# Both self attentions of a perceiver stack: queries and keys stacked in two halves of the token axis, and a choice mask that goes through memory once

### What does this kernel compute?

```python
def _L0_attn_ref(x, wq, w_down, wk_up, wv_up, wo):      # x = _layernorm(stream)
    q = (x @ wq).reshape(B, T, H, D)
    lat = x @ w_down                                    # 64 latents
    k = (lat @ wk_up).reshape(B, T, H, D)
    v = (lat @ wv_up).reshape(B, T, H, D)
    q = _apply_rope(q, cos, sin)
    k = _apply_rope(k, cos, sin)
    scores = jnp.einsum('bqhd,bkhd->bhqk', q, k) * scale
    pages = jnp.arange(T) // PAGE_SIZE
    allowed = pages[None, :] <= pages[:, None]
    scores = jnp.where(allowed[None, None], scores, jnp.finfo(scores.dtype).min)
    attn = jax.nn.softmax(scores, axis=-1)
    return jnp.einsum('bhqk,bkhd->bqhd', attn, v).reshape(B, T, E) @ wo

def _L1_attn_ref(x, Wq, bq, Wk, bk, Wv, bv, Wo, bo, Ws1, bs1, Ws2, bs2):
    q, k, v = ...                                       # projections with biases
    imp = jax.nn.sigmoid(jax.nn.relu(x @ Ws1 + bs1) @ Ws2 + bs2)[..., 0]
    _, idx = jax.lax.top_k(imp, K)                      # K = 16 of 64 tokens of each item
    sel = jnp.zeros((Bx, Sx), bool).at[jnp.arange(Bx)[:, None], idx].set(True)
    m2 = sel[:, :, None] | sel[:, None, :]
    masked = jnp.where(m2[:, None, :, :], scores, -jnp.inf)
    w = jax.nn.softmax(masked, axis=-1)
    return jnp.einsum('bhqk,bkhd->bqhd', w, v).transpose(0, 2, 1, 3).reshape(Bx, Sx, Dx) @ Wo + bo
```

### What does the change do?

Queries and keys are stacked by halves of the token axis (1024 tokens), each with its own semaphore, and the pairs 0 to 7 wait for half one alone. The number of stacking DMAs doubles and each has half the bytes. The rotary chunks are interleaved as q0, q1, k0, k1, q2, q3, k2, k3; for the last four VectorE makes the high part instead of ScalarE, and GpSimd makes the rests of k2 and k3 between its first query builds. In the second self attention the first two chunks of queries and keys are projected ahead of and between the matmuls of the choice, and the mask is written once to memory (CHOSEN) and read back by four DMAs instead of spread by sixteen. ScalarE loads the table of the exponential at the start of each self attention.

```diff
-        def split_halves(role, eng, call, done, stacked, kind, by_act=()):
+        def split_halves(role, eng, call, done, stacked, kind, h, by_act=()):
+            stacked_s = sem(f"halves_{kind}{h}")
+            cols = slice(h * 1024, (h + 1) * 1024)
...
-                eng.wait_ge(done[0], done[1] + NC - 1)
+                eng.wait_ge(*done)
...
+                        eng.dma_start(stacked[row:row + 32, g, cols], pair).then_inc(stacked_s, 16)
+                        eng.dma_start(stacked[row + 34:row + 50, g, cols], parts[c0:c0 + 16, order[2], cols]).then_inc(stacked_s, 16)
...
         def self_attention(...):
+            mask_rows = (sem("mask_rows"), 16 * (4 + 4 * past))
...
             def pe_maxima(p):
+                if p == pairs // 2:
+                    eng.wait_ge(*k_stacked[1])
...
             if role == "act":
+                nc.scalar.activation(WARM[:, :], epst[:, :], ACT.Exp)
...
             if role == "pool":
+                eng.wait_ge(*q_stacked[0])
                 eng.wait_ge(*mask_rows)
                 for p in range(pairs):
+                    if p == pairs // 2:
+                        eng.wait_ge(*q_stacked[1])
                     pool_queries(p)
+                    if between:
+                        between(p)
...
+        def rotary(role, eng, kind, c, srcT, ready):
+            at = c // 2 * 4 + c % 2 + (2 if kind == "k" else 0)
+            lo, hi = lo_bank(at % 4), hi_bank(at % 4)
...
+                if at >= 4:
+                    eng.wait_ge(s["rot"], at + 1)
+                    nc.vector.tensor_copy(ck(parts[:, 0, :], c), ck(sums, c)).then_inc(s["hi_late"], 1)
+            if role == "act" and at < 4:
...
         def choice_stage(role, eng, ready):
+            queries((0, 1))
+            # ws1 matmuls and Relu of the four chunks
+            keys((0, 1))
+            # Sigmoid table load, ws2 matmuls, Sigmoid; the DMA of its rows is issued by ScalarE
+            if role == "pe":
+                queries((2, 3), (lo, 2 * NC + 2))
+                keys((2, 3), (lo, 2 * NC + 4))
+            # VectorE: the top 16, then queries((2, 3)) and keys((2, 3))
...
+            def masks_out():
+                if role == "sp":
+                    eng.wait_ge(s["not"], 2)
+                    eng.dma_start(CHOSEN.rearrange("k (b q) -> b k q", b=B), NSB[:, :, :]).then_inc(s["spread"], 16)
+            def mask_dmas():
+                if role == "sp":
+                    eng.wait_ge(s["spread"], 16)
+                    for k in range(2):
+                        for row in (HALF, 64 + HALF):
+                            eng.dma_start((KSA, QS)[k][row:row + 1, :, :],
+                                          CHOSEN[k:k + 1, :].unsqueeze(1).broadcast_to([1, 4, N])).then_inc(sem("mask_rows"), 16)
+            q_stacked[0] = split_halves(role, eng, 1, (lo, 2 * NC + 2), QS, "q", 0)
+            masks_out()
+            k_stacked[0] = split_halves(role, eng, 1, (lo, 2 * NC + 4), KSA, "k", 0, (0, 1))
+            mask_dmas()
+            q_stacked[1] = split_halves(role, eng, 1, (lo, 2 * NC + 6), QS, "q", 1)
+            k_stacked[1] = split_halves(role, eng, 1, (lo, 2 * NC + 8), KSA, "k", 1)
...
         def program(role, eng):      # first self attention
+            turn("q", 0)
+            latents(role, eng, 0, s)
+            latents(role, eng, 1, s)
+            turn("q", 1)
+            turn("k", 0)
+            latents(role, eng, 2, s)
+            latents(role, eng, 3, s)
+            turn("k", 1)
+            turn("q", 2)
+            turn("q", 3)
+            if role != "pool":
+                turn("k", 2)
+                turn("k", 3)
+            for h in range(2):
+                q_stacked[h] = split_halves(role, eng, 0, (rot_lo, 4 * h + 2), QS, "q", h)
+                k_stacked[h] = split_halves(role, eng, 0, (rot_lo, 4 * h + 4), KSA, "k", h, () if h else (0, 1, 2))
+            self_attention(role, eng, SA0, q_stacked, k_stacked, C, (sem("rot_rot"), 2 * NC),
+                           lambda p: turn("k", p + 2) if p < 2 else None)
```

More of the change, by code:

```diff
@@ L206, in bass_perceiver_kernel @@
     ROUTED = nc.dram_tensor("routed", (E, N), F32, kind="Internal").ap()
+    CHOSEN = nc.dram_tensor("chosen", (2, N), BF16, kind="Internal").ap()
     ctx = ExitStack()
@@ L406, in split_rows @@
             return stacked_s, (call + 1) * 12 * 16
-        def split_halves(role, eng, call, done, stacked, kind, by_act=()):
-            stacked_s = sem(f"halves_{kind}")
+        def split_halves(role, eng, call, done, stacked, kind, h, by_act=()):
+            stacked_s = sem(f"halves_{kind}{h}")
+            cols = slice(h * 1024, (h + 1) * 1024)
             parts, order = (HLQ, (0, 0, 1)) if kind == "q" else (HL, (0, 1, 0))
             if role == "sp" or role == "act" and by_act:
-                eng.wait_ge(done[0], done[1] + NC - 1)
+                eng.wait_ge(*done)
                 for g in by_act if role == "act" else [g for g in range(4) if g not in by_act]:
-                    for h in range(2):
-                        row, c0 = 64 * h, 32 * g + 16 * h
+                    for half in range(2):
+                        row, c0 = 64 * half, 32 * g + 16 * half
                         if kind == "q":
-                            pair = parts[c0:c0 + 16, 0:1, :].broadcast_to([16, 2, N])
+                            pair = parts[c0:c0 + 16, 0:1, cols].broadcast_to([16, 2, 1024])
                         else:
-                            pair = parts[c0:c0 + 16, :, :]
-                        eng.dma_start(stacked[row:row + 32, g, :], pair).then_inc(stacked_s, 16)
-                        eng.dma_start(stacked[row + 34:row + 50, g, :], parts[c0:c0 + 16, order[2], :]).then_inc(stacked_s, 16)
+                            pair = parts[c0:c0 + 16, :, cols]
+                        eng.dma_start(stacked[row:row + 32, g, cols], pair).then_inc(stacked_s, 16)
+                        eng.dma_start(stacked[row + 34:row + 50, g, cols], parts[c0:c0 + 16, order[2], cols]).then_inc(stacked_s, 16)
             return stacked_s, (call + 1) * 16 * 16
@@ L436, in stack_queries, with project_split @@
                         eng.dma_start(QS[row + 34:row + 50, g, cols], HLQ[c0:c0 + 16, 1, cols]).then_inc(sem(name), 16)
-        def project_split(role, eng, call, weights, bname, ready, parts, bank=lo_bank, chunks=range(NC)):
+        def project_split(role, eng, call, weights, bname, ready, parts, bank=lo_bank, chunks=range(NC), at=None, free=None):
             pe_s, hi_s, lo_s = sem("proj_sum"), sem("proj_hi"), sem("proj_lo")
-            n = call * NC
             for c in chunks:
+                n = at(c) if at else call * NC + c
                 if role == "pe":
                     eng.wait_ge(ready[0], ready[1] + c)
+                    if free:
+                        eng.wait_ge(*free)
                     nc.tensor.matmul(bank(c), weights, ck(T, c), start=True, stop=True).then_inc(pe_s, 1)
                 if role == "act":
-                    eng.wait_ge(pe_s, n + c + 1)
+                    eng.wait_ge(pe_s, n + 1)
                     nc.scalar.activation(ck(parts[:, 0, :], c), bank(c), ACT.Identity,
@@ L450, in project_split @@
                 if role == "dve":
-                    eng.wait_ge(hi_s, n + c + 1)
+                    eng.wait_ge(hi_s, n + 1)
                     nc.vector.scalar_tensor_tensor(ck(parts[:, 1, :], c), bank(c), bias(bname), ck(parts[:, 0, :], c),
                                                    ALU.add, ALU.subtract).then_inc(lo_s, 1)
-            return lo_s, n + 1
+            return lo_s, call * NC + 1
         def split_weights(role, eng, att, call):
@@ L1093, in cross_attention, with self_attention @@
                             sp_context(b + 4)
-        def self_attention(role, eng, att, q_stacked, k_stacked, src, banks_ready):
+        def self_attention(role, eng, att, q_stacked, k_stacked, src, banks_ready, between=None):
             pairs, kk, rows = B // 2, att.values_k, HALF + 1
@@ L1104, in self_attention @@
             before = pairs * past
-            mask_rows = (sem("mask_rows"), 16 * (4 + 16 * past))
+            mask_rows = (sem("mask_rows"), 16 * (4 + 4 * past))
             half = [slice(64 * h, 64 * h + rows) for h in range(2)]
@@ L1281, in self_attention @@
                 eng.wait_ge(sem("ones_set"), 3)
-                eng.wait_ge(*k_stacked)
+                eng.wait_ge(*k_stacked[0])
                 eng.wait_ge(*mask_rows)
@@ L1330, in self_attention @@
             if role == "pool":
-                eng.wait_ge(*q_stacked)
+                eng.wait_ge(*q_stacked[0])
                 eng.wait_ge(*mask_rows)
@@ L1545, in add_to_stream @@
             return s, 1
-        def rotary(role, eng, call, wname, rows, srcT, ready, parts, sums):
-            s = {k: sem(f"rot_{k}") for k in ("pe", "cos", "sin", "rot", "hi", "lo")}
-            n = call * NC
+        def rotary(role, eng, kind, c, srcT, ready):
```

(143 more changed lines are left out.)

### Where does the old version spend its time?

One profiled execution on the slowest core, in us unless ns is written; L12 is line 12 of the kernel. 1 busy time (PEld: TensorE's weight loads), 2 busy tenths in 40 slices (PEclk: granted clock), 3 DMA queues, 4 the chain that ended last, 5 costly groups with the idle time before them and its releaser, 6 DMA issues. The chain is left out here.

```text
span 1914.2 us, 68172 instructions
## 1 busy us (share of the span) xinstructions
PE 1739.0 (91%) x29702; PEld 1098.4 (57%) x29724; DVE 1391.9 (73%) x2413; ACT 1244.9 (65%) x2174; POOL 579.3 (30%) x463
## 2 busy tenths in 40 slices
PE   7899999999989578699989999999999999847898
PEld 5477777777765265344446666666666665535443
DVE  2677777777753584677679889988988987356565
ACT  3377777777744283224268888888888888347243
POOL 4222222223130350466512222223223220033365
PEclk8899999999999788899979999999999999869999
DMA  4355555555500301365566556555655552040011
GB/s 158 94 140 138 150 144 145 140 141 151 125 11 0 66 4 35 102 172 138 139 106 104 96 106 103 99 106 100 103 105 97 101 93 28 1 69 4 28 45 39
DMA packets 67196, 178.40 MB, mean 93 GB/s; under 512 B 20532, under 2 KB 24756, under 8 KB 66484
## 3 DMA queue, kind: packets, MB, share of 16 engines
q1 hardware_dynamic: 64756, 170.85, 40.7%
q10 hardware_dynamic: 2144, 3.20, 0.7%
HBM read 84.39 MB, written 1.31 MB: 45 GB/s over the span
## 5 line engine op out<-in xcount | busy, mean ns | idle before, releaser
L734 ACT ACTIVATE Pb<-ps 128x512 f32<-128x512 f32 (+1 forms) x832 | 451.7, 597 | 50.1 <-PE ps L678 31.2
L701 PE MATMUL ps<-Pb,V 128*17 128x64 f32 (+1 forms) x13312 | 380.6, 248 | 0.7 <-ACT Pb L734 0.7
L813 DVE TENSOR_REDUCE MX<-ps 128x2 f32<-128x804 f32 (+1 forms) x384 | 364.1, 984 | 22.1 <-PE ps L642 20.8
L701 PEld LDWEIGHTS ps<-Pb,V 128*17 128x17 f32 (+1 forms) x13312 | 250.5, 97 | 87.2 <-issue 43.2
L815 DVE TENSOR_REDUCE MX<-ps 128x1 f32<-128x402 f32 (+1 forms) x512 | 266.0, 569 | 30.7 <-PE ps L646 24.7
L857 POOL TENSOR_TENSOR ABO<-CT 128x1601 bf16<-128x1601 f32 x43 | 123.0, 2861 | 532.7 <-DMA CT<-ctxT 532.7
L737 ACT ACTIVATE Pb<-ps 128x1024 f32<-128x1024 f32 (+1 forms) x224 | 204.6, 959 | 41.0 <-PE ps L682 38.3
L642 PE MATMUL ps<-KST,QW 50*128 50x402 bf16 (+1 forms) x1024 | 176.3, 340 | 12.8 <-issue 3.1
L678 PE MATMUL ps<-QW,KST 50*128 50x128 bf16 (+1 forms) x3328 | 165.6, 219 | 4.2 <-ACT Pb L734 2.4
L760 ACT ACTIVATE V<-ps 128x512 f32<-128x512 f32 (+1 forms) x256 | 129.3, 520 | 41.4 <-PE ps L582 34.2
L646 PE MATMUL ps<-KST,QW 96*128 96x402 bf16 (+1 forms) x512 | 148.8, 340 | 5.8 <-POOL QW L847 0.8
(11 more groups left out here) (271 smaller groups left out, 3166.8 us busy)
## 6 DMA issues: line engine op xcount, KB each, us to landing
CT<-ctxT SPq DMA_DIRECT2D x43, 800.5 KB, 4.7
KST<-HL SPq DMA_DIRECT2D x320, 100.1 KB, 3.0
KST<-C SPq DMA_DIRECT2D x320, 100.1 KB, 3.0
Pb<-routed SPq DMA_DIRECT2D x44, 256.0 KB, 4.0
ABO<-ctxT SPq DMA_DIRECT2D x10, 800.5 KB, 5.4
T<-ctxT SPq DMA_DIRECT2D x10, 800.5 KB, 4.3
KST<-HL SPq DMA_DIRECT2D x128, 50.0 KB, 2.7
KST<-C SPq DMA_DIRECT2D x128, 50.0 KB, 2.7
```

The costliest lines, as they stand in the source:

```text
L701: mm = nc.tensor.matmul(ps[32 * quad:32 * quad + m, SUM, oc:oc + nh * S], V[0:n, b % 2, tile, v0:v0 + m], Pb[0:n, buffer(b, x), ti * att.W ...
L734: nc.scalar.activation(Pb[0:n, buffer(b, x), i * 512:(i + 1) * 512], score_bank(b, x, i)[0:n, :], ACT.Exp, scale=att.scale).then_inc(exps, 1)
L813: nc.vector.reduce_max(MX[:, b % 2, 2 * j:2 * j + 2], work(job)[:, :, 0:n], AX.X).then_inc(freed["dve"], 1)
```

### How long did it take before?

| what | before |
|---|---|
| time, median of 3 runs | 1915.25 us (1915.21 to 1915.48) |
| profiled execution: its own time, and its span | 1916.08 us, span 1914.2 us |
| TensorE busy | 1739.0 us (91% of the span) |
| VectorE busy | 1391.9 us (73%) |
| ScalarE busy | 1244.9 us (65%) |
| GpSimd busy | 579.3 us (30%) |
| mean granted TensorE clock | 0.951 of full |

### Did it help?

The edit saved 0.72% of the run time.

| what | before | after |
|---|---|---|
| time, median | 1915.37 us (4 runs, 1915.21 to 1915.82) | 1903.15 us (4 runs, 1899.44 to 1907.56) |
| ratio | | 0.9928, 95% interval 0.9904 to 0.9953 |
| profiled execution: its own time, its span | 1916.08 us, 1914.2 us | 1899.44 us, 1897.7 us |

By the ratio the kernel became faster by 0.72% (1 - 0.9928), which is 13.8 us of 1915.37; the interval gives 9.0 to 18.4 us, and the two medians lie 12.2 us apart. The profiled execution of after is the fastest of its four, so its 16.5 us less (1914.2 - 1897.7) must be read stage by stage.

What follows compares the result with a forecast made beforehand. The prediction took the approach to each self attention, waiting for the last key-stacking DMA, as the bound. It summed 1915.25 - 10.5 (first attention) - 8.7 (second attention) = 1896 us, in a range of 1888 to 1904 us.

Steps and rivals of the forecast that it cites:

- Everything waits until the last DMA has stacked keys: Approach to each self attention: the last key-stacking DMA sets the start; TensorE idles 10.37 us in the first, 18.19 in the second.
- the rests of k0 and k1: First attention, rotary work: the rests of these two key chunks should be ready near 642 us.
- the twelve issues: First attention, ScalarE's queue: twelve DMAs at 0.7 to 0.83 us each end near 652 us and land 2.5 us later.
- Second attention: Choice near 1681.5 us, DMAs landed near 1693, two query builds, pair starts near 1695.3: 7.5 us plus 1.28 for the table, 8.7.
- The table load: Ahead of the first exponential in each self attention: loading the table early takes 1.28 us off the path.
- I expect no stall: Half two's 32 more SyncE issues land about 19 us after the first pair starts; pair 8 asks about 23 us after.
- The rival: Pipeline: TensorE stays at half clock, 1.16 us more for each of 32 pairs, 37 us, giving 1933 us; slower given 0.03.
- the first attention's term: First attention: pair starts near 655 us instead of 664.4, 9.4 us, and early table load 1.28 us; counted as 10.5 us.

### Why was the prediction right, and where its gain was too high?

**Main cause: the self attentions begin once half of their stacked tokens has landed.** The approach, the time from the last scaling of the layer norm ahead to the first exponential, fell from 46.11 to 38.51 us in the first and from 44.36 to 35.57 us in the second self attention, 16.4 us together, while the kernel went from 1915.37 to 1903.15 us (ratio 0.9928, 0.9904 to 0.9953). With everything of the change kept but the first pair waiting for both halves, the kernel took 1931.63 us in one run, 16.7 us more than before, and its approaches took 53.35 and 52.07 us. The reordering, the mask's way, the 64 smaller DMAs and the early table load together do not pay without the early start. The change in the first attention alone gave 1906.81 us, in the second alone 1904.31 us (before: 1914.93 us on that chip).

**The forecast of 1896 us in a range of 1888 to 1904 us** held in direction and range, and was about 7 us too low at the median. Point by point:

- "Everything waits until the last DMA has stacked keys": right for the kernel before, where TensorE idled 10.37 and 18.19 us until such a DMA. For the first attention of the kernel after it was carried over, and that is the step that failed: the sum had no term for VectorE. 10.5 us were predicted (9.4 for the start and 1.28 for the table load, which make 10.7), 7.6 us measured. VectorE still turns all eight chunks, and now also casts the last four, before it may clear the output banks and reduce the first maxima. TensorE's wait was ended by VectorE's last rotary sum, and the first reduction came 7.15 us earlier than before (38.53 to 31.38 us after the layer norm), not 9.4.
- Where the missing 3 us lie: the first maxima were forecast at 28.5 us after the layer norm (655 - 626.54) and came at 29.33, and from there to the first exponential it took 9.18 us, where 8.23 us before less the table load would have made 6.95. Of these 2.2 us, 1.4 are the reduction's wait for VectorE (it began 2.05 us after the maxima, before 0.65) and 0.8 the way from the first reduction to the exponential, where a small VectorE step (L1260) took 0.75 us twice beside GpSimd's query builds and 0.18 us twice before. With the sine product and the sum of the last two key chunks left out, the first maxima came 27.75 us after the layer norm, a DMA ended the wait again, and the first exponential came at 36.14 us.
- The DMAs themselves landed about as forecast, partly by luck: the rests of k0 and k1 were ready 2.4 us later than said (17.8 us after the layer norm; 642 - 626.54 is 15.5), and the twelve issues took 0.65 us each instead of up to 0.83, so the burst ended 25.7 us after the layer norm, as forecast (652 - 626.54 = 25.5).
- The forecast gives VectorE's late work no time of its own. In the trace it was slower than such work alone: beside GpSimd's query builds the sum took 1.48 us and the cast 1.15 us, alone 0.69 and 0.43 us.
- Second attention: 8.7 us predicted, 8.8 us measured (44.36 - 35.57). The choice, the eight key DMAs on SyncE's queue, the mask through memory and then two query builds ended in that order. That the number fits so well is luck in part: the first maxima came 0.7 us earlier than forecast (27.36 us after the layer norm, forecast 1695.3 - 1667.24 = 28.06), and the way from there to the exponential was 0.7 us longer (8.21 us; 8.81 before less 1.28 makes 7.53).
- The table load: 1.28 us predicted for each attention, 1.29 and 1.27 us measured by taking it out. The Trainium skill, in "ScalarE: Activation LUTs", section "What ACT_TABLE_LOAD costs", gives 1283 ns for the load and with a drain 2.66 us for every switch of set. The traces agree on the load (1.28 us); of the drain, nothing showed up in the time that the early load saved.
- "I expect no stall" for half two: right. No wait on a DMA stands among those of the maxima matmuls after. The last of its key DMAs was issued 14.9 and 18.5 us after the first maxima, and pair 8 began 27.2 and 27.3 us after them.
- The rival, half clock throughout the pipeline for 1933 us, did not come: the granted clock there was 0.91 and 0.89, before 0.86 and 0.91. In the kernel with less late work for VectorE the first pipeline ran at 0.71 and took 53.56 us, 2.4 us more than before; no run shows it at 0.5.

**The rest of the distance** is not fully explained. The measured approaches make 16.4 us of the 19.2 us summed, so 2.8 of the 7 us are the first attention's term. The median fell by 12.2 us, 4.2 less than the approaches, but the interval of the ratio, 9.0 to 18.4 us, holds 16.4. In the profiled executions the two output stages and the second pipeline gave 7.0 us back (1.5 + 3.5 + 2.0) at a lower granted clock, and the untouched first 620 us were 5.6 us shorter at a higher one. Filler matmuls in TensorE's idle places brought the output stages from 30.17 and 30.90 us down to 26.60 and 27.75 us at nearly full clock and the kernel to 1896.25 us, which shows what the clock costs. Whether the change itself draws more half clock into these stages, or these executions drew it by chance, the runs do not settle. The output stage behind the first attention took 26.51 to 30.17 us in the four profiled kernels that start it early and have no filler, and 28.64 and 28.75 us in the two with whole stacks there, which speaks for chance. Behind the second attention it took 28.96 to 30.90 us in four with the early start and 27.39 and 29.51 us in the two without, which leaves a small effect possible.

### What carries over to other kernels?

When a pipeline waits for a large rearrangement, let the first part of it be complete early and start on that; check that the last part lands before it is asked for, because smaller DMAs cost nearly the same issue time each (here 0.64 us for half the bytes against 0.68). Once the DMA wait is shortened, redo the sum for every engine that must be free at the start: the next gate may be one that had slack before. Table loads belong into a wait ahead of the first use. Where a change moves 1% or less, compare stages between the same two events, and read the granted clock of each before explaining its length.

### What did the runs show of the hardware?

- The same kernel scatters more than its first runs show: before took 1915.21 to 1915.82 us in four runs and 1906.94 to 1920.90 us in 14 runs on another chip. Eight traces put the untouched code ahead of the first self attention at 620.96 to 628.97 us, so a single profiled execution can be 8 us off in code that nobody changed.
- The same f32 matmuls of the output projection ran at either level of the clock (1.2 and 2.4 GHz) within one kernel, 592 ns as median and 1222 ns at most. These are the rows, from the view of that line after:

```profile
L1397 PE MATMUL ps<-Pb,W x64: 592/592/1222, 550.4 to 1767.6; 128*128 128x512 f32 x64
```

- The output stage behind the first attention, the same code in four kernels, took 26.51, 28.20, 29.33 and 30.17 us at a granted clock of 0.94, 0.88, 0.79 and 0.77. An estimate from the first and the last: with only two levels of the clock, a stage at 0.77 spends 0.46 of its time at the lower one, 13.9 us of 30.17, and one at 0.94 spends 3.2 us of 26.51, so each us at half clock costs about 0.34 us there ((30.17 - 26.51) / (13.9 - 3.2)).
- A stacking DMA of the queries was issued every 0.64 us with 1024 tokens and every 0.68 us with 2048: the count, far more than the size, set the length of the burst. With two queues issuing at once the whole ones were slower: in the first attention before, the key DMAs took 0.88 us each on ScalarE's queue (653.12 to 659.27 us for eight); the half-size ones took 0.65 us there, also beside SyncE's.
- VectorE's work between SBUF tiles ran slower beside GpSimd's query builds: the sum of 128x512 f32 took 1.48 us instead of 0.69, the cast to bf16 1.15 instead of 0.43. A product that read PSUM took 0.68 us beside such a build as well (at 652.53 us in the kernel with less late work for VectorE).
